# The last batch's expert output, norm, residual and store in two halves of 256 tokens

## The diff under test

Three parts of the last batch (`B - 1`) are cut in two by tokens, 0 to 255 and 256 to 511. TensorE sums the first half in bank 7 and the second in bank 6. For the first three hidden chunks both halves follow each other chunk by chunk; for chunks 3 to 9 all matmuls of the first half come ahead of all of the second. ScalarE copies each half by itself, VectorE and GpSimd norm and add each half by itself, in order, and two transfers store them. The output buffer of the norm is `yv` and no longer `yc`.

```diff
@@ SyncE @@
-            for c in range(B):
+            for c in range(B - 1):
                 store(c)
-            sp.wait_ge(out_done, 16 * B)
+            for half in range(2):
+                at = slice(NT * (B - 1) + 2 * half, NT * (B - 1) + 2 * half + 2)
+                sp.wait_ge(out_ready, B + half)
+                sp.dma_start(out_view[:, at, :], x_sb[:, at]).then_inc(out_done, 16)
+            sp.wait_ge(out_done, 16 * (B + 1))
@@ GpSimd @@
-            power(ROWS_O[3])
+            for half in range(2):
+                n = ROWS_O[3] + half
+                pool.wait_ge(var_done, LN1 + n)
+                nc.gpsimd.tensor_tensor(rstd[n % 2][:, 0:2], vareps[n % 2][:, 0:2], minus_half[:, 0:2],
+                                        ALU.pow).then_inc(rstd_done, 1)
@@ VectorE @@
-            n, c = ROWS_O[3], B - 1
-            dve.wait_ge(exp_out, B)
-            y_stats(n, c)
-            dve.wait_ge(rstd_done, LN1 + n)
-            dve.wait_ge(centred, n - 1)
-            for i in range(NT):
-                V.tensor_scalar(yc[:, i], y_sb[:, c, i * D:(i + 1) * D], meanvar[n % 2][:, i, 0:1],
-                                rstd[n % 2][:, i:i + 1], ALU.subtract, ALU.mult)
-            dve.drain()
-            xs = x_sb[:, NT * c:NT * c + NT]
-            dve.wait_ge(out_ready, B - 1)
-            V.tensor_tensor(xs, yc[:], xs, ALU.add).then_inc(out_ready, 1)
+            def last_stats(half):
+                n = ROWS_O[3] + half
+                dve.wait_ge(exp_out, B + half)
+                dve.wait_ge(centred, ROWS_O[2] - 1 + half)
+                for i in range(2):
+                    at = D * (2 * half + i)
+                    V.bn_stats(stats[:, i], y_sb[:, B - 1, at:at + D])
+                dve.drain()
+                for i in range(2):
+                    V.bn_aggr(meanvar[n % 2][:, i], stats[:, i])
+                dve.drain()
+                V.tensor_scalar_add(vareps[n % 2][:, 0:2], meanvar[n % 2][:, 0:2, 1], EPS).then_inc(var_done, 1)
+
+            def last_rows(half):
+                n = ROWS_O[3] + half
+                dve.wait_ge(rstd_done, LN1 + n)
+                for i in range(2):
+                    at = D * (2 * half + i)
+                    V.tensor_scalar(yv[:, 2 * half + i], y_sb[:, B - 1, at:at + D], meanvar[n % 2][:, i, 0:1],
+                                    rstd[n % 2][:, i:i + 1], ALU.subtract, ALU.mult)
+                dve.drain()
+                xs = x_sb[:, NT * (B - 1) + 2 * half:NT * (B - 1) + 2 * half + 2]
+                dve.wait_ge(out_ready, B - 1)
+                V.tensor_tensor(xs, yv[:, 2 * half:2 * half + 2], xs, ALU.add).then_inc(out_ready, 1)
+
+            last_stats(0)
+            last_rows(0)
+            last_stats(1)
+            last_rows(1)
@@ ScalarE @@
-            expert_output(3)
+            for half in range(2):
+                act.wait_ge(exp_ps, B + half)
+                at = slice(2 * D * half, 2 * D * half + 2 * D)
+                A.copy(y_sb[:, B - 1, at], bank[7 - half][:, at]).then_inc(exp_out, 1)
@@ TensorE @@
+            def last_down(first, last, half):
+
+                for i in range(first, last):
+                    if i == 0 and half == 0:
+                        pe.wait_ge(exp_out, B - 1)
+                        pe.wait_ge(feat_out, B)
+                    pe.wait_ge(eh_done, K * (B - 1) + i + 1)
+                    for j in (2 * half, 2 * half + 1):
+                        done = mm(bank[7 - half][:, j * D:(j + 1) * D], eh[:, i, j * P:(j + 1) * P],
+                                  ws3[:, i] if i < SC else we2[:, i - SC],
+                                  start=(i == 0 and j == 2 * half), stop=(i == K - 1), skip_group_check=True)
+                if last == K:
+                    done.then_inc(exp_ps, 1)
...
                 for i in range(7, K):
-                    down(c, i - 7, i - 6)
+                    if c < B - 1:
+                        down(c, i - 7, i - 6)
+                    else:
+                        last_down(i - 7, i - 6, 0)
+                        last_down(i - 7, i - 6, 1)
                     shares(c, i)
...
+                elif c < B - 1:
+                    down(c, 3, K)
                 else:
-                    down(c, 3, K)
+                    last_down(3, K, 0)
+                    last_down(3, K, 1)
```

## What the kernel has to compute

```python
def _layernorm(x, axis=-1, eps=1e-05):
    m = jnp.mean(x, axis=axis, keepdims=True)
    v = jnp.var(x, axis=axis, keepdims=True)
    return (x - m) / jnp.sqrt(v + eps)

def _L1_ffn_ref(x, gate_w, w1, w2, sfc1, sfc2, sfc3):
    ...
    shared = jnp.einsum('bls,ds->bld', jax.nn.silu(jnp.einsum('bld,sd->bls', x, sfc1)) * jnp.einsum('bld,sd->bls', x, sfc2), sfc3)
    ...
    h = jax.nn.silu(jnp.einsum('td,ehd->teh', xf, w1))
    moe = jnp.einsum('teh,te,edh->td', h, dispatch, w2)
    return moe.reshape(B, L, D) + shared
...
x = x + _layernorm(_L1_ffn_ref(_layernorm(x, axis=-1), ...), axis=-1)
```

## Where the time went without the edit

| what | value |
|---|---|
| median of 3 runs | 597.17 us (596.0 to 599.09) |
| the profiled execution's own time | 594.9 us |
| its span | 593.1 us |
| TensorE busy | 548.1 us (92%) |
| VectorE busy | 370.4 us (62%) |
| ScalarE busy | 332.0 us (56%) |
| GpSimd busy | 342.2 us (58%) |
| mean granted TensorE clock | 0.992 |

### Its profile

One profiled execution on the slowest core, in us unless ns is written; L12 is line 12 of the kernel. 1 busy time (PEld: TensorE's weight loads), 2 busy tenths in 40 slices (PEclk: granted clock), 3 DMA queues, 4 the chain that ended last, 5 costly groups with the idle time before them and its releaser, 6 DMA issues.

```text
span 593.1 us, 10430 instructions
## 1 busy us (share of the span) xinstructions
PE 548.1 (92%) x3656; PEld 392.1 (66%) x3656; DVE 370.4 (62%) x992; ACT 332.0 (56%) x845; POOL 342.2 (58%) x464
## 2 busy tenths in 40 slices
PE   2858899999999999999999999899999999999994
PEld 1524556656666666656666575578888788878874
DVE  5636665666866667775758766168455647768752
ACT  2414766676666767666676676473644536352240
POOL 3215667566788786988576895214125474755521
PEclk9998999999999999999999999999999999999998
DMA  8411333221111111111111100000000000000001
GB/s 208 88 51 39 108 120 117 86 83 57 55 54 55 54 36 72 37 54 56 53 55 38 71 36 36 1 2 2 1 0 1 2 1 1 1 2 18 19 2 35
DMA packets 19876, 26.78 MB, mean 45 GB/s; under 512 B 3248, under 2 KB 10544, under 8 KB 19568
## 3 DMA queue, kind: packets, MB, share of 16 engines
q1 hardware_dynamic: 19824, 26.12, 13.6%
HBM read 8.28 MB, written 1.05 MB: 16 GB/s over the span
## 4 chain that ended last, share of the span: by engine, by line
PE 57%; POOL 15%; DVE 11%; issue 5%; DMA 5%; ACT 4%; DVEq 2%; SPq 1%; POOLq 0%; ACTq 0%
PE banks L1274 10%; PE banks L1104 9%; PE banks L1111 9%; PE banks L1150 8%; POOL probs L421 6%; DMA rope_s<-rope_b 4%; PE banks L1161 3%; POOL k_rot L413 3%; POOL yc L430 2%; DVE rope_b L597 2%; POOL q_rot L413 2%; PE banks L1093 2%; POOL xns L430 1%; PE banks L1351 1%; PE banks L1353 1%
## 5 line engine op out<-in xcount | busy, mean ns | idle before, releaser
L907 ACT ACTIVATE probs<-banks,negmax 128x512 f32<-128x512 f32 (+3 forms) x256 | 132.3, 525 | 64.5 <-DVE negmax L603 62.1
L421 POOL TENSOR_SCALAR probs<-probs,recip 128x512 f32<-128x512 f32 (+3 forms) x256 | 132.9, 535 | 49.5 <-DVE recip L609 49.3
L603 DVE TENSOR_REDUCE negmax<-banks 128x2 f32<-128x1024 f32 (+3 forms) x128 | 102.2, 820 | 60.5 <-PE banks L1104 60.4
L1111 PEld LDWEIGHTS banks<-ident,probs 128*128 128x128 f32 x640 | 69.1, 141 | 66.9 <-issue 38.8
L1111 PE MATMUL banks<-ident,probs 128*128 128x128 f32 x640 | 97.2, 282 | 4.7 <-POOL probs L421 3.3
L1104 PE MATMUL banks<-k_rot,q_rot 64*128 64x256 f32 (+3 forms) x512 | 96.7, 476 | 3.1 <-POOL k_rot L413 3.1
L392 POOL TENSOR_TENSOR rstd<-vareps,minus_half 128x4 f32<-128x4 f32 x28 | 28.7, 1025 | 92.7 <-DVE vareps L554 92.6
L1150 PE MATMUL banks<-pt,lat_tok 128*64 128x256 f32 (+3 forms) x512 | 76.0, 439 | 0.0
L413 POOL TENSOR_TENSOR q_rot<-rope_a,rope_s 128x512 f32<-128x512 f32 x32 | 40.8, 1275 | 46.7 <-DMA rope_s<-rope_b 46.7
L918 ACT COPY pt<-banks 128x512 f32<-128x512 f32 x64 | 38.0, 594 | 38.2 <-PE banks L1111 38.2
L597 DVE TENSOR_TENSOR rope_b<-banks,rope 128x512 f32<-128x512 f32 x64 | 43.9, 687 | 17.2 <-PE banks L1082 14.1
(11 more groups left out here) (166 smaller groups left out, 958.7 us busy)
## 6 DMA issues: line engine op xcount, KB each, us to landing
rope_s<-rope_b SPq DMA_DIRECT2D x128, 128.0 KB, 2.0
w<-in_w SPq DMA_DIRECT2D x2, 768.0 KB, 4.3
rope<-in_rope SPq DMA_DIRECT2D x4, 256.0 KB, 10.2
we<-in_we SPq DMA_DIRECT2D x2, 512.0 KB, 3.5
out_x<-x_sb SPq DMA_DIRECT2D x4, 256.0 KB, 2.3
x_sb<-in_x SPq DMA_DIRECT2D x1, 768.0 KB, 5.4
wqk_raw<-in_wqk SPq DMA_DIRECT2D x2, 384.0 KB, 11.9
wvu<-in_wvu SPq DMA_DIRECT2D x1, 512.0 KB, 6.8
```

Of the source, the lines that this page charges most:

```text
L421: last = nc.gpsimd.tensor_scalar(cols, cols, recip[:, par, k, u:u + 1], 1.0, ALU.mult, ALU.mult)
L603: V.tensor_reduce(negmax[:, par, k], score_ps[k % 2][:, :, 0:n], AX.X, ALU.max, negate=True).then_inc(max_done, 1)
L907: last = A.activation(probs[par][:, u, query_tile_at(j):query_tile_at(j + 1)], score_ps[k % 2][:, u, 0:P * (j + 1)], ACT.Exp, bias=negmax[ ...
L1111: last = tr(ps[:, at + (j - kt) * P:at + (j - kt + 1) * P], probs[m.parity(ahead)][:, u, query_tile_at(j) + kt * P:query_tile_at(j) + (kt ...
```

## Timing with the edit

The kernel now needs 0.53% less time.

| what | before | with the change |
|---|---|---|
| median of 12 runs | 597.25 us (595.87 to 600.36) | 594.55 us (592.06 to 596.07) |
| ratio | 1 | 0.9947, 95% interval 0.9931 to 0.9963 |
| the profiled execution's own time | 594.9 us | 594.67 us |
| its span | 593.1 us | 592.9 us |
| TensorE, VectorE, ScalarE, GpSimd busy | 548.1, 370.4, 332.0, 342.2 us | 548.6, 371.2, 331.7, 342.2 us |

A forecast was written before the change was run, and what follows sets the result against it. The kernel's end was taken as one serial chain behind TensorE's last matmul. Savings of 1.6 us in halved steps, about 0.2 before the power and 0.3 in the store, 2.1 off 597.17, gave 595.1 us, range 593.5 to 596.8.

The forecast's parts named there:

- TensorE's stream: The last batch's 56 second-layer expert matmuls: they keep their number, so their end should stay at 585.15 us.
- The first half is out of the way in time: First half's sums complete near 581.95 us, its chain ends near 585.5, hardly holding up the second half.
- The sum, 2.1 us: Savings behind the last matmul: 1.6 us in halved steps, about 0.2 before the power, 0.3 in the store.
- copy: Second half's copy after the last matmul: taken as half of its row, saving 0.29 us.
- statistics, with what follows up to the power: Second half's statistics save 0.43 us; of the 0.79 us between their end and the power, about 0.2 goes.
- the power, to the norm's start: GpSimd's power in the last chain: one instruction of 1.03 us for four columns, left whole, saving nothing.
- norm and addition: Second half's last VectorE steps, each taken as half: norm saves 0.55 us, addition 0.34 us.
- store: Last store, 128 KB in place of 256 KB: lands 0.3 us sooner, 2.0 against 2.3 us.
- The way to a slower end: Small instructions' fixed costs dominate: first chain takes 5.2 us, second statistics start 1.4 us later, 598.6 us; slower by over 0.5%: 0.04.
- The size: Whole kernel: 2.1 us or 0.35% less; chance 0.22 of faster by over 0.5%, 0.74 of within 0.5%.

## Review

### Why the prediction was right

**The main cause.** The first 256 tokens' copy, norm and addition, 3.38 us from 584.15 to 587.53, now run while TensorE still multiplies for the second 256, so only the chain of the second 256, of shorter steps, is left behind the last matmul. The stretch from the last matmul to the end of the span fell from 7.95 to 5.67 us. With TensorE's order alone put back, chunk by chunk through both halves, it was 8.07 and 8.08 us in two traces, at ratios to before of 0.998 (0.9954 to 1.0006) and 0.9995 (0.9975 to 1.0014). With the order, the two banks and the two copies kept, and all steps behind them whole, it was 7.74 us. So both are needed, the order and the halved steps.

**TensorE's stream.** It was said to keep its matmuls, and so its end at 585.15 us. Its last 56 matmuls took 6.41 us in every trace, with one bank or two. Its end did not stay but came at 587.23, because the work up to the end of the attention stage had run longer in that execution: ScalarE's last copy there started at 386.5 us, against 384.3. The unaltered kernel before, traced a second time, had that copy at 387.8 and its stream's end at 588.72. So this shift is not the change's doing.

**The first half is out of the way in time.** The first 256 tokens' sums were said to be complete 3.2 us into the stream and through its chain 3.55 us later, just as the second copy ends. The copy started 3.33 us into the stream, the chain took 3.38 us, and it ended 0.11 us ahead of the second copy. That is little room: a first chain longer by some 0.2 us, an estimate, would have held up the second half.

**The sum, 2.1 us.** For the second half's steps behind the last matmul, each was taken as half of its old duration, but for the power and the store:

| step | saving forecast, us | measured, us |
|---|---|---|
| copy | 0.29 | 7.95 - 7.74 = 0.21 (steps behind the copies whole) |
| statistics, with what follows up to the power | 0.63 | 1.66 - 1.13 = 0.53 |
| the power, to the norm's start | 0 | 1.06 - 0.73 = 0.33 |
| norm and addition | 0.89 | 1.87 - 1.10 = 0.77 |
| store | 0.3 | 2.70 - 2.26 = 0.44 |
| together | 2.1 | 2.28 |

The row of statistics is from their start to the power's start (585.81 to 587.47 before, and 587.68 to 588.81 with the change), that of norm and addition from the norm's start to the addition's end (588.53 to 590.40, and 589.54 to 590.64).

**The step that was mis-sized is the power.** The raising to -1/2 on GpSimd was taken as one instruction of 1.03 us that stays whole. With two columns in place of four GpSimd took 0.70 to 0.72 us. From these two points about 0.16 us belong to each column and about 0.4 us to the instruction, an estimate. The error the other way was to halve VectorE's and ScalarE's steps outright: a copy went from 0.59 to 0.37 us, four statistics in 0.87 to two in 0.48, four norms in 1.11 to two in 0.60, an addition from 0.69 to 0.42. None halves. A straight line through the two sizes leaves about 0.15 us of the copy and of the addition, which stay one instruction, and about 0.09 us of the statistics and of the norms, which go from four instructions to two, that does not shrink; these are estimates from two points each. The two errors nearly cancel, 0.33 us too little for the power and 0.30 us too much for the copy, the statistics and the norm and addition. That the sum comes so close is in part luck; what is left is the store's 0.14 us. The Trainium skill, "VectorE: DVE Perf Modes", section "The TRN2 errata — SBUF-src ops pay a fixed extra latency per instruction", gives (N+151)/0.96 ns for an fp32 addition of N columns; worked out from it as an estimate, 512 columns cost 691 ns and 256 columns 424 ns. The traces' 0.69 and 0.42 us agree.

**The store.** 0.3 us was read from another kind of transfer of 128 KB, which lands after 2.0 us. These stores land after 1.8 us, and with one store of 256 KB put back into the changed kernel the time behind the last addition rose from 2.26 to 2.77 us. The Trainium skill, "DMA: Bandwidth & Descriptors", section "Anatomy of one DMA — SWDGE (gpsimd) path", fits a transfer issued by GpSimd as about 2.0 us plus the bytes at 436 GB/s; 128 KB less would be 0.30 us by it, an estimate. These stores go by SyncE's queue and not by that path, and the measured 0.4 to 0.5 us are more than that.

**The way to a slower end.** It was that the small instructions hardly shrink, so that the first half's chain takes the full 5.2 us of the whole one and holds up the second. It took 3.38 us. What such a collision costs was seen when TensorE's order alone was put back: the second half's statistics waited for the first half's addition, 2.49 us beyond their input, and the gain was gone.

**The size.** Forecast were 2.1 us, 0.35%. The traces give 2.28 us, 0.38%; the two timings of the change gave ratios of 0.9947 (0.9931 to 0.9963) and 0.9962 (0.9939 to 0.9986). The median of 594.55 us lies 0.55 us below the forecast 595.1. Whether the gain is over or under 0.5%, the timings leave open: their intervals reach to both sides. Single timings of this kernel are uneven at this size: beside the second timing of the change (median 596.48 us) the kernel with only TensorE's order put back had a median of 596.41 us, and only its second timing and the stretch told them apart.

### What to carry to other kernels

Where the last stage is a serial chain behind a matmul stream, cut it by rows so that the first part's sums are complete early; both parts are needed, as splitting the work behind the matmuls without their order gave nothing here (8.07 us for 7.95), and the order with only the copy split gave 0.21 us. Check that the first part's chain is through before the second part's copy is (3.38 us beside 3.49 us here, both from the first copy's start), because VectorE's program takes the two halves in order. To price a halved instruction, take less than half off, and do not leave an operation out because it has only a few columns: the power shrank from 1.03 to 0.71 us. Where executions differ by more than the gain, read distances inside the traces beside the times.

### What the runs showed of the hardware that was not expected

- GpSimd's power on 128x2 took 0.70 to 0.72 us, and on 128x4 1.03 us (27 of them between 1.006 and 1.044 us in the trace after): a third less for two columns less.
- 128 KB less in the last store was worth about 0.5 us, more than the 0.3 us forecast. From the last addition's end to the span's end it took 2.70, 2.69, 2.73 and 2.77 us with a last store of 256 KB, and 2.26, 2.23, 2.21 and 2.22 us with one of 128 KB.
- Two executions of the kernel before differed by 3.5 us in when ScalarE's last copy of the attention stage started (384.3 and 387.8 us), at granted clocks of 0.992 and 0.993, and two of the kernel with TensorE's order put back by 4.4 us (385.6 and 390.0 us, at 0.992 and 0.993). From that copy to the last matmul it took 200.7 to 200.9 us in all eight traces. Of the two executions of before, the later one had TensorE wait 5.9 us for GpSimd's softmax rows in that stage, the other 3.3 us.
